# Regrouping the runs of each adjacency tile over the 16 DMA engines in a two-layer graph network

### What does this kernel compute?

```python
h = jnp.maximum(_layernorm(x, axis=-1), 0.0)
# L0
e = jnp.concatenate([par_u[0]*par_u[1]*(diag_u[:, None]*h_u @ W_u) + h_u,
                     par_i[0]*par_i[1]*(diag_i[:, None]*h_i @ W_i) + h_i])
g = adj @ (adj.T @ e)
x = x + layernorm(g) * ln_gamma + ln_beta + h
# L1 on relu(layernorm(x)): attention and pruning of adj's entries by thresholds,
# then two products with the pruned matrix
x = x + _L1_gnn_ref(jnp.maximum(_layernorm(x, axis=-1), 0.0), ..., adj)
```

### What was edited?

A panel of a slab consists of 128 runs, one for each partition, stored one after another. Before, run p belonged to partition p. Now run 16k+e belongs to partition 8e+k (e from 0 to 15, k from 0 to 7). The host writes the panel in that order, and the DMA's source is a view with the dimensions e, k, block and column; the tile that it fills is the same as before.

```diff
+ENGINES = 16
 CORES = 8
...
-        self.slab_v = [[i[f"slab{c}"][OWN * at:OWN * (at + cols)].rearrange("(p b n) -> p b n", p=P, b=OB)
+        self.slab_v = [[i[f"slab{c}"][OWN * at:OWN * (at + cols)].rearrange("(k e b n) -> e k b n", e=ENGINES, k=P // ENGINES, b=OB)
                         for at, cols in zip(PANEL_AT, PANELS)] for c in range(CORES)]
...
-        sp.dma_start(tile(u), o.slab_v[slab][panel][:, b:b + n, :]).then_inc(loaded[nth][slot], 16)
+        sp.dma_start(tile(u), o.slab_v[slab][panel][:, :, b:b + n, :]).then_inc(loaded[nth][slot], 16)
...
 def by_panel(slab):
 
-    panels = [slab[:, at:at + cols].reshape(OB, P, cols) for at, cols in zip(PANEL_AT, PANELS)]
-    return np.concatenate([np.swapaxes(panel, 0, 1).reshape(-1) for panel in panels])
+    panels = [slab[:, at:at + cols].reshape(OB, ENGINES, P // ENGINES, cols) for at, cols in zip(PANEL_AT, PANELS)]
+    return np.concatenate([panel.transpose(2, 1, 0, 3).reshape(-1) for panel in panels])
```

### What does the profiler show before the change?

One profiled execution on the slowest core, in us unless ns is written; L12 is line 12 of the kernel. 1 busy time (PEld: TensorE's weight loads), 2 busy tenths in 40 slices (PEclk: granted clock), 3 DMA queues, 4 the chain that ended last, 5 costly groups with the idle time before them and its releaser, 6 DMA issues.

```text
span 333.5 us, 3362 instructions; the slowest of 8 cores (327.8 to 333.5 us)
## 1 busy us (share of the span) xinstructions
PE 274.7 (82%) x1431; PEld 127.4 (38%) x1431; DVE 74.5 (22%) x149; ACT 43.1 (13%) x99; POOL 2.5 (1%) x15
## 2 busy tenths in 40 slices
PE   0579899998999795589977958997875999999972
PEld 0436344443533231163422314432221344548652
DVE  4632776617025000000700000051000003200004
ACT  1204211101500000051000004200000123000002
POOL 2000000000000000000000000000000000000000
PEclk9999999997999799979998978999798699999996
DMA  6999999999999999999999999999999999978940
GB/s 161 333 344 334 332 354 334 348 340 349 336 344 339 348 341 346 344 339 346 351 334 346 341 349 337 346 349 337 341 354 339 334 350 344 336 265 255 297 163 25
DMA packets 9811, 106.74 MB, mean 320 GB/s; under 512 B 1088, under 2 KB 2368, under 8 KB 4544
## 3 DMA queue, kind: packets, MB, share of 16 engines
q1 hardware_dynamic: 9792, 106.49, 94.1%
HBM read 106.32 MB, written 0.16 MB: 319 GB/s over the span
## 4 chain that ended last, share of the span: by engine, by line
DMA 46%; PE 44%; DVE 4%; ACT 3%; issue 1%; SPq 0%; DVEq 0%; ACTq 0%
DMA own_ring<-slab 44%; PE ps L1926 31%; PE ps L1913 5%; PE ps L1903 3%; ACT own_turned L1731 3%; DMA own_x<-x_turned 2%; PE ps L1954 2%; DVE own_emb L1818 1%; DVE own_h L1816 1%; PE ps L1940 1%; PE ps L2006 1%; PE ps L1943 1%; PE ps L1894 0%; ACT own_wide L1739 0%; DVE own_rest L1885 0%
## 5 line engine op out<-in xcount | busy, mean ns | idle before, releaser
L1926 PE MATMUL ps<-own_ring,own_emb 128*64 128x512 f32 (+1 forms) x880 | 199.3, 593 | 32.5 <-DMA own_ring<-slab 27.0
L1926 PEld LDWEIGHTS ps<-own_ring,own_emb 128*64 128x64 f32 x880 | 67.7, 144 | 143.0 <-issue 95.1
L1786 DVE COPY own_edge<-ps 128x512 f32<-128x512 f32 (+2 forms) x7 | 3.8, 540 | 201.1 <-PE ps L1940 174.7
L1913 PE MATMUL ps<-own_ident,own_ring 128*128 128x128 f32 x200 | 32.4, 307 | 19.3 <-DMA own_ring<-slab 13.3
L1913 PEld LDWEIGHTS ps<-own_ident,own_ring 128*128 128x128 f32 x200 | 23.8, 153 | 31.3 <-issue 12.7
L1731 ACT ACTIVATE own_turned<-ps 128x512 f32<-128x512 f32 (+1 forms) x55 | 28.4, 557 | 25.0 <-PE ps L1913 24.5
L1739 ACT ACTIVATE own_wide<-ps 128x512 f32<-128x512 f32 (+1 forms) x7 | 3.8, 536 | 208.5 <-PE ps L1926 208.5
L1838 DVE TENSOR_REDUCE own_greatest<-own_turned 128x1 f32<-128x5120 f32 x5 | 27.4, 5479 | 5.4 <-ACT own_turned L1731 5.4
L1954 PE MATMUL ps<-own_turned,own_edge 128*64 128x320 f32 x152 | 26.5, 434 | 0.0
L1954 PEld LDWEIGHTS ps<-own_turned,own_edge 128*64 128x64 f32 x152 | 12.9, 137 | 12.6 <-issue 8.4
L1903 PEld LDWEIGHTS ps<-own_small,own_h_t 64*128 64x128 f32 x80 | 10.5, 205 | 6.8 <-issue 6.8
(11 more groups left out here) (52 smaller groups left out, 47.4 us busy)
## 6 DMA issues: line engine op xcount, KB each, us to landing
own_ring<-slab SPq DMA_DIRECT2D x31, 2560.0 KB, 30.9
own_ring<-slab SPq DMA_DIRECT2D x8, 1280.0 KB, 31.2
own_ring<-slab SPq DMA_DIRECT2D x15, 640.0 KB, 7.7
own_ring<-slab SPq DMA_DIRECT2D x1, 1536.0 KB, 12.9
own_x<-x_turned SPq DMA_DIRECT2D x8, 160.0 KB, 22.3
own_ring<-slab SPq DMA_DIRECT2D x1, 1024.0 KB, 8.0
own_ring<-slab SPq DMA_DIRECT2D x1, 384.0 KB, 6.4
own_ring<-slab SPq DMA_DIRECT2D x1, 256.0 KB, 3.1
```

The lines of the kernel that those rows point to most:

```text
L1913: done = nc.tensor.transpose(k.bank(TURN_BANKS[n % 2], P, m * P), tile(u)[:, at, c:c + P], o.ident[:])
L1926: done = nc.tensor.matmul(k.bank(PANEL_BANK[panel], cols, rows=slice(D * half, D * half + D)), o.emb[:, b, :], tile(u)[:, at, q * cols:(q ...
```

### What were the times without the change?

| | |
|---|---|
| time, median of 3 runs | 334.86 us (333.06 to 335.98) |
| the profiled execution's own time | 335.39 us |
| its span, slowest core (core 5) | 333.5 us; cores 327.8 to 333.5 us |
| TensorE busy / VectorE busy / ScalarE busy | 274.7 us (82%) / 74.5 us (22%) / 43.1 us (13%) |
| DMA moved | 106.74 MB in 9,811 packets, mean 320 GB/s |
| granted TensorE clock, by core | 0.946 to 0.968 |
| chain that ended last | DMA 46%, TensorE 44%, VectorE 4%, ScalarE 3% |

### What did the forecast say?

The prediction took the stream of adjacency tiles, at its steady DMA rate, to bound the kernel. 334.9 us less about 1 us for locality gave a forecast of 334.0 us, 80% range 327 to 339.

### Faster or slower?

Change in run time: +50.7%.

The changed kernel takes 504.07 us (median of 10 runs, 499.49 to 505.9) against 333.71 us before (10 runs, 333.06 to 335.98): a ratio of 1.5069, 95% interval 1.501 to 1.5129. The spans of the eight cores are 492.0 to 501.1 us in the profiled execution, so no single core stands out.

What follows compares the result with a forecast made beforehand.

Steps and rivals of the forecast that it cites:

- removes no byte, no transfer and no wait: Whole tile stream: bytes, transfers and waits stay as before, so the only term left is the rate.
- keep their length and their landing partitions: Tile loads: runs stay the same; only addresses read at one moment move together, 160 KB to 20 KB apart.
- 160 KB between the engines' reads: Big tiles before the change: 16 engines read at one moment 160 KB apart, 20 KB apart after it.
- a gain of about 1 us: Whole kernel: a small gain in locality takes about 1 us off 334.9 us.
- The stream of tiles sets the end: Steady stretch, about 10 to 285 us: adjacency tiles set the end, TensorE waits for them, at 340 to 345 GB/s.
- the term is its rate: Steady stretch of 275 us: only the DMA rate can change; 1% of it is 2.8 us.
- the rate hardly depends on where the engines read: From 250 to 285 us, runs and distances half as long, yet 340 against 345 GB/s: speaks against a large term.
- The strongest way to the other side: Steady stretch: 16 neighbouring reads crowd the memory, 344 to 334 GB/s, 8.2 us more, 343 us; slower by over 1%: 0.18.

### Why was the prediction wrong?

**The main cause.** The changed source view has 16 leading rows of 8 runs where the one before had 128 rows. With it, the 16 engines walk in step and hold each other up: the steady rate falls from 344 to 215 GB/s, a 20 KB packet takes 1,574 instead of 862 ns (medians), and the four wide panels alone cost 146 of the 170 us. Three runs show it. With the runs put back far apart and only the 16-row view kept, the kernel took 499.83 us, so it is the view and not where the runs lie. With the changed kernel untouched and two transfers added, of 4 and 12 rows, which set some engines back, it took 420.05 us (433.17 us in a second run), and the rate rose from 213 GB/s to between 294 and 325 GB/s, so the same transfers are faster out of step. With one added transfer of 8 rows, which set eight engines back against the other eight, it took 510.16 us, at 214 GB/s, so not any loss of step will do. A fourth run points to the side on which they meet: the kernel before with its runs left in place, but with 16 neighbouring partitions filled by each transfer, took 793.45 us at 125 GB/s. That the engines work in pairs, and that they meet at the way into SBUF, is argued from these runs and from the packets' doubled time; no record shows it.

The Trainium skill, SBUF — State Buffer, section "Door 1: The DMA port swizzle", has partitions enter by 16 ports, four neighbouring partitions and the four that lie 32 further on by the same one, and gives 8 ports a ceiling of about 218 GB/s. The trace agrees with that figure: 215 GB/s. The Trainium skill, DMA: Bandwidth & Descriptors, section "The descriptor swizzle", says that in a transfer to 128 partitions each engine writes the partitions of one port, 0 to 3 and 32 to 35 for the first; that would be the kernel before. With partition 8e+k for engine e, as the change has it, engines e and e+4 write partitions 32 apart at every step, so that 8 of these ports would be in use at a time. No record here carries an engine's number, so which partitions an engine fills, before or after, is argued from the runs, not seen.

**The step that failed.** The prediction said that the change removes no byte, no transfer and no wait, and that the runs "keep their length and their landing partitions", so that only the source addresses move. Every run does land in its old partition. What moved, as far as the runs let one say, is which engine brings it and when, and thus which partitions are filled at the same moment. The prediction took the assignment in the change's description, partitions 8e to 8e+7 for engine e, for one that held before as well: that is where its 160 KB between the engines' reads come from, which no run shows. So it priced only the reading side, at a gain of about 1 us; the rate fell by 129 GB/s instead, and the kernel lost 170 us.

**What held.** The stream of tiles sets the end, the term is its rate, and 1% of the rate is worth about 2.8 us. That arithmetic holds for the loss as well: a stretch of 275 us at 344 GB/s takes 165 us more at 215 GB/s, of 170 us measured. That the rate hardly depends on where the engines read also held: with the runs far apart again, the 16-row view stayed at 215 GB/s, and with 128 rows and pieces of 4 KB side by side the kernel took 342.38 us at 333 GB/s, 2.5% more than before.

**The rival.** The strongest way to the other side was a collision in the memory, sized as one low slice of the profile before, 334 GB/s, for 343 us. It had the direction right, but not the cause nor the size: with the runs far apart again the loss stayed. The spread of the slices shows how one layout varies, 331 to 354 GB/s, not what another assignment of the engines can do, here 215 GB/s.

**Also not the cause.** The granted TensorE clock fell (core means of 0.946 to 0.968 before, 0.832 to 0.842 after) and the matmuls of the products took 692 instead of 593 ns on average. But TensorE was busy for only 328 of 501 us and waited for tiles, while the DMA share stayed at about 1.0. And a source view of 16 rows is not slow as such, as the run of 420.05 us with engines set back shows. The same two transfers ahead of the first tile gave 471.4 to 500.2 us on seven cores and 429.0 us on one, where the rate climbed from 216 to 391 GB/s in mid-span; why only there is open.

### What carries over to other kernels?

When a DMA's access pattern changes its leading dimension, ask again which engine fills which partitions at the same moment, even if no byte lands elsewhere; keep 128 leading rows on both sides, and change the layout behind them. A DMA share of 0.9 with a lower rate means that packets take longer, so look at the durations of equal packets: a tight band at twice the shortest one suggests two engines at one resource. To tell where they collide, move one side at a time, and set some engines back against the others.

### What did the runs show of the hardware?

- The engines kept step for nearly a whole kernel. In the changed kernel the 16 completion writes of every big tile came 1.4 to 2.7 us apart on the slowest core, under two packets' time, and the rate lay between 209 and 224 GB/s from slice 2 to slice 32. A lag given once lasted some 200 us: the writes came 10 to 18 us apart, at 280 to 351 GB/s.
- Being out of step was not enough. With eight engines set back against eight, the writes of a tile came 4.1 to 5.8 us apart and the rate stayed at 214 GB/s; with engines set back ahead of the first tile, two cores had them 11.3 and 12.9 us apart and stayed at 222 and 229 GB/s.
- Transfers of 16 partitions queued one behind another, all of them 16 engines wide, made 125 GB/s where transfers of 128 partitions made 345.
- With some engines set back ahead of the first tile, a single core reached 361 to 391 GB/s in some slices, above the 331 to 354 GB/s on the page before, while the slowest core of the same run took 500.2 us.
